# Keys and the heads' output transposed by DMA, and the attention step reordered, in a gated-slot-attention and feed-forward kernel on eight cores

**Trace summary.** How to read it: one execution, slowest core, us unless ns; L and a number is a source line. 1 busy time by engine, 2 the same in 40 slices (tenths; PEclk the granted TensorE clock), 3 DMA queues, 4 the chain that set the end, 5 groups by cost and what they waited for, 6 DMA issues and landing times.

```text
span 1537.4 us, 25570 instructions; the slowest of 8 cores (1532.2 to 1537.4 us)
## 1 busy us (share of the span) xinstructions
PE 1484.7 (97%) x8288; PEld 725.2 (47%) x8448; DVE 706.0 (46%) x1383; ACT 566.8 (37%) x1095; POOL 519.4 (34%) x817
## 2 busy tenths in 40 slices
PE   5999999999999999999999999999999999999997
PEld 2455555555555555444444444444444444444443
DVE  0155454545444446653462462552543643642632
ACT  1465555555555555541230230330320320421410
POOL 2056666666666666633201101102102002002002
PEclk9999999999999999999999999999999999999999
DMA  9925446544545456778104004012021021031001
GB/s 139 162 68 108 104 118 131 117 114 104 120 102 124 101 124 121 155 181 265 42 1 124 14 3 121 14 36 101 1 69 69 1 83 55 1 93 72 15 28 55
DMA packets 78093, 132.82 MB, mean 86 GB/s; under 512 B 45422, under 2 KB 49548, under 8 KB 76044
## 3 DMA queue, kind: packets, MB, share of 16 engines
q1 hardware_dynamic: 65292, 88.72, 20.5%
q0 software_dynamic: 12672, 42.47, 15.3%
HBM read 114.89 MB, written 50.36 MB: 107 GB/s over the span
## 4 chain that ended last, share of the span: by engine, by line
PE 92%; DVE 3%; issue 2%; ACT 1%; DMA 1%; POOL 0%; DVEq 0%; POOLq 0%; ACTq 0%
PE ps L483 28%; PE ps L660 26%; PE ps L458 14%; PE ps L503 7%; PE ps L474 6%; PE ps L441 2%; PE ps L644 2%; PE ps L466 2%; DMA wk_s<-wk 1%; PE ps L606 1%; PE ps L652 1%; PE ps L488 1%; PE ps L526 1%; DVE otm L717 1%; PE ps L598 1%
## 5 line engine op out<-in xcount | busy, mean ns | idle before, releaser
L483 PE MATMUL ps<-x1t,w 128*128 128x512 bf16 x2004 | 443.0, 379 | 5.0 <-DVE uu L702 2.3
L483 PEld LDWEIGHTS ps<-x1t,w 128*128 128x128 bf16 x2048 | 199.6, 98 | 241.8 <-issue 3.4
L893 ACT ACTIVATE sn<-ps,fwork 128x512 bf16<-128x512 f32 x256 | 175.6, 686 | 258.3 <-PE ps L483 244.2
L702 DVE SCALAR_TENSOR_TENSOR uu<-sn,fwork,ps 128x512 bf16<-128x512 bf16 x256 | 190.9, 746 | 122.2 <-ACT sn L893 122.0
L421 POOL TENSOR_TENSOR small<-small 128x1 f32<-128x1 f32 x31 | 6.0, 193 | 645.9 <-DVE yp L821 645.9
L660 PE MATMUL ps<-w,ach 128*128 128x512 bf16 x911 | 204.1, 379 | 0.9
L660 PE MATMUL ps<-w,acl 128*128 128x512 bf16 x907 | 203.6, 379 | 1.1
L997 ACT ACTIVATE junky<-yp 128x1024 bf16<-128x1024 f32 x31 | 32.8, 1057 | 406.3 <-DVE yp L821 393.4
L821 DVE SCALAR_TENSOR_TENSOR yp<-ps,xr 128x512 f32<-128x512 f32 x64 | 41.7, 689 | 257.5 <-PE ps L660 218.7
L660 PEld LDWEIGHTS ps<-w,acl 128*128 128x128 bf16 x928 | 90.8, 98 | 109.4
L660 PEld LDWEIGHTS ps<-w,ach 128*128 128x128 bf16 x928 | 90.7, 98 | 109.6
(11 more groups left out here) (130 smaller groups left out, 1622.0 us busy)
## 6 DMA issues: line engine op xcount, KB each, us to landing
xres<-x SPq DMA_DIRECT2D x32, 512.0 KB, 5.6
x1f_scr<-x1f SPq DMA_DIRECT2D x32, 512.0 KB, 3.5
xr<-x1f_scr SPq DMA_DIRECT2D x32, 512.0 KB, 3.3
y<-yp SPq DMA_DIRECT2D x31, 512.0 KB, 2.8
xc<-xt POOLq DMA_DIRECT2D x8, 1024.0 KB, 11.2
x1b_scr<-x1f POOLq DMA_DIRECT2D x32, 256.0 KB, 6.7
w2b_scr<-w POOLq DMA_DIRECT2D x16, 512.0 KB, 8.5
w<-w POOLq DMA_DIRECT2D x16, 512.0 KB, 11.4
```

What stands on the lines that cost most here:

```text
L483: k = mm(out[:], w1[f // 8][:, f % 8, dc, :], x1t[:, dc, :], start=dc == 0, stop=dc == 7)
L702: v.scalar_tensor_tensor(uu[m % 2][:], sn[m % 2][:], CC[:, f:f + 1], ps[bank[n]][:], ALU.mult, ALU.add).then_inc(S["dv_u"], 1)
L893: act(sn[m % 2][:], src[:], AF.Sin, scale=0.1, bias=BS[:, f:f + 1]).then_inc(S["ac_fill"], 1)
```

**Starting point.**

- time, median of 3 runs: 1539.92 us (1539.53 to 1801.55)
- profiled execution, its time: 1538.89 us
- its span, slowest core: 1537.4 us (cores: 1532.2 to 1537.4)
- TensorE busy: 1484.7 us, 97%
- VectorE, ScalarE, GpSimd busy: 706.0, 566.8, 519.4 us
- TensorE's share of the chain that ended last: 92%
- granted TensorE clock, mean of each core: 0.995 to 0.998

**Task.**

```python
B, T, D, H, K, V, M, D_FF = 16, 2048, 1024, 4, 256, 256, 64, 4096
q = silu(x @ Wq); k = silu(x @ Wk); v = x @ Wv          # (b, t, H, 256)
f = log_sigmoid(x @ Wf) / 8; s = 1 - exp(f)             # (b, t, H, 64)
def step((hk, hv), t):
    hk = hk * exp(f_t) + k_t[..., :, None] * s_t[..., None, :]
    p = softmax(einsum('bhk,bhkm->bhm', q_t * K**-0.5, hk))
    hv = hv * exp(f_t)[..., None] + s_t[..., :, None] * v_t[..., None, :]
    return (hk, hv), einsum('bhm,bhmv->bhv', p, hv)
o = scan(step)
o = o * rsqrt(mean(o * o, -1) + 1e-5) * g_norm_w
x = layernorm(x + o.reshape(b, t, H * V) @ Wo)
hidden = x @ W1 + b1
act = relu(hidden + (cos(th) * w_re + sin(th) * w_im) * w_im * sin(th + 0.1 * hidden) * 0.1)
y = layernorm(x + act @ W2 + b2)
```

**Patch.** From unit 4 on the keys of a unit are transposed by a DMA of SyncE's queue from SBUF to SBUF, issued two units ahead into one of four buffers; units 0 to 3 keep the transposes on TensorE. The keys lie unit by unit in SBUF for it. The normalised output of the heads is transposed by such a DMA in every unit, so TensorE's transposes of it and VectorE's copy of them are gone. The norm of unit u's output now stands at the end of VectorE's step u, Wo's product of unit u - 1 at the end of TensorE's step u, and the residual, the statistics and the norm of x1 of unit u - 2 in step u. The gates' product stands before the transposes T, and the filler products f[2] and f[3] fill the places behind T and W. The last units' W1 products use other PSUM banks.

```diff
-    kf = [at("kf%d" % i, 92 + 16 * i, [128, 8, 512], BF16) for i in range(2)]
+    kf = [at("kf%d" % i, 92 + 16 * i, [128, 4, 8, 128], BF16) for i in range(2)]
...
-    ktm = at("ktm", 148, [128, D], BF16)
+    ktm = [at("ktm%d" % i, kb, [128, 8, 128], BF16) for i, kb in enumerate((148, 199, 201, 203))]
...
-            return qk if u % 4 == 3 else [qk[0], ("v", u + 1, 1), qk[1], qk[2]]
+            return [qk[0], ("v", u + 1, 1), qk[1], qk[2]]
...
-            return [("z", u + 1), ("v", u + 1, 0),
-                    ("v", u + 1, 1) if u % 4 == 3 else qk_item(u // 4 + 1, 4 * (u % 4) + 3)]
+            return [("z", u + 1), ("v", u + 1, 0), qk_item(u // 4 + 1, 4 * (u % 4) + 3)]
...
+    KD = 4
+    kt_uses = {u: sum(1 for w in range(KD, u + 1) if w % 4 == u % 4 and has_update(w)) for u in range(NU)}
...
+            def key_transpose(u):
+                if u % 4 == 0:
+                    e.wait_ge(S["ac_fill"], idx[("k", u // 4, 7)] + 1)
+                e.wait_ge(S["pe_D"], updates_before(u - 3))
+                e.dma_start(out=ktm[u % 4][:], in_=kf[u // 4 % 2][:, u % 4].rearrange("p f t -> p (f t)"),
+                            transpose=True).then_inc(S["d_kT%d" % (u % 4)], 16)
+            def out_transpose(u):
+                e.wait_ge(S["dv_on"], 4 * u + 4)
+                if u >= 1:
+                    e.wait_ge(S["pe_A"], u)
+                e.dma_start(out=ofm[:], in_=otm[:].rearrange("p r h f -> p (r h f)"), transpose=True
+                            ).then_inc(S["d_oT"], 16)
...
+                if KD <= u + 2 < NU and has_update(u + 2):
+                    key_transpose(u + 2)
                 if u + 1 < NU and has_update(u + 1):
                     decay(u + 1)
-                if u >= 1:
-                    e.wait_ge(S["po_x1f"], u)
-                    e.dma_start(out=x1f_h.ap()[(u - 1) * 128:u * 128, :], in_=x1f[:]).then_inc(S["d_sxf"], 16)
...
+                if u >= 2:
+                    store_x1(u - 2)
+                out_transpose(u)
...
-                e.wait_ge(S["dv_Z"], u + 1)
-                e.tensor_tensor(sml[:, 36:40], sml[:, 4:8], sml[:, 4:8], ALU.mult).then_inc(S["po_zz"], 1)
-                e.wait_ge(S["po_zz"], 2 * u + 1)
-                e.tensor_scalar(sml[:, 8:12], sml[:, 36:40], 256.0 * EPS, 0.0, ALU.mult, ALU.add).then_inc(S["po_zz"], 1)
-                if u + 1 < NU:
-                    gate_P(u + 1)
                 if has_update(u):
                     n = updates_before(u)
                     e.wait_ge(S["dv_hkT"], n + 1)
@@ -385,6 +410,19 @@
                                     .broadcast_to([128, 4, 2, 64]), ALU.mult).then_inc(S["po_hkc"], 1)
                     e.wait_ge(S["po_hkc"], n + 1)
                     e.tensor_copy(hkb[:], hkc[:].rearrange("p h a m -> p (h a) m")).then_inc(S["po_hkb"], 1)
+                    e.wait_ge(S["dv_hv"], n + 1)
+                    e.wait_ge(S["d_ebc%d" % (u % 2)], 16 * eb_uses[u])
+                    e.tensor_tensor(hvb[(u + 1) % 2][:], hvt[:], ebc[u % 2][:].rearrange("p (r a) -> p r a", a=1)
+                                    .broadcast_to([128, 2, 256]), ALU.mult).then_inc(S["po_hvb"], 1)
+                e.wait_ge(S["dv_Z"], u + 1)
+                e.tensor_tensor(sml[:, 36:40], sml[:, 4:8], sml[:, 4:8], ALU.mult).then_inc(S["po_zz"], 1)
+                e.wait_ge(S["po_zz"], 2 * u + 1)
+                e.tensor_scalar(sml[:, 8:12], sml[:, 36:40], 256.0 * EPS, 0.0, ALU.mult, ALU.add).then_inc(S["po_zz"], 1)
+                if u >= 2:
+                    x1_stats(u - 2)
+                    x1_norm(u - 2)
+                if u + 1 < NU:
+                    gate_P(u + 1)
...
-                    x1_stats(u - 1)
-                    x1_norm(u - 1)
+            x1_stats(NU - 2)
+            x1_norm(NU - 2)
...
-            def out_transpose(u):
-                e.wait_ge(S["dv_on"], 4 * u + 4)
-                for i in range(8):
-                    k = tr(psb[2][:, i * 128:(i + 1) * 128], otm[:, i // 4, i // 2 % 2, (i % 2) * 128:(i % 2) * 128 + 128],
-                           i == 0, i == 7)
-                k.then_inc(S["pe_oT"], 1)
             def out_product(u):
-                e.wait_ge(S["dv_oTe"], u + 1)
+                e.wait_ge(S["d_oT"], 16 * (u + 1))
...
-                if has_update(u):
+                if u < KD:
                     if u >= 2:
-                        e.wait_ge(S["dv_res"], 2 * (u - 1))
+                        e.wait_ge(S["dv_res"], 2 * (u - 1) - 1)
                     for i in range(8):
-                        k = tr(psb[4][:, i * 128:(i + 1) * 128], k_[:, i, t0:t0 + 128], i == 0, i == 7)
+                        k = tr(psb[4][:, i * 128:(i + 1) * 128], k_[:, u % 4, i, :], i == 0, i == 7)
                     k.then_inc(S["pe_kT"], 1)
                 product(f[0])
...
-                    e.wait_ge(S["dv_kt"], updates_before(u) + 1)
+                    if u < KD:
+                        e.wait_ge(S["dv_kt"], u + 1)
+                    else:
+                        e.wait_ge(S["d_kT%d" % (u % 4)], 16 * kt_uses[u])
+                        e.wait_ge(S["dv_res"], 2 * (u - 1) - 1)
...
-                               ktm[:, (2 * h + kc) * 128:(2 * h + kc + 1) * 128],
...
+                    if u >= 2:
+                        e.wait_ge(S["dv_res"], 2 * (u - 1))
...
                     k.then_inc(S["pe_D"], 1)
                 product(m[0])
...
                 product(m[1])
-                if u >= 1:
-                    out_transpose(u - 1)
-                if f[1] is not None:
-                    product(f[1])
+                product(f[1])
+                if u + 1 < NU:
+                    if u >= 1:
+                        e.wait_ge(S["dv_on"], 4 * u)
+                    gates(u + 1)
                 e.wait_ge(S["dv_p2"], u + 1)
                 for i in range(4):
                     k = tr(psb[3][:, i * 128:(i + 1) * 128],
                            (p2 if i < 2 else pp[u % 2])[:, (i % 2) * 128:(i % 2) * 128 + 128], i == 0, i == 3)
                 k.then_inc(S["pe_T"], 1)
-                if u >= 1:
-                    if has_update(u):
-                        e.wait_ge(S["dv_hv"], updates_before(u) + 1)
-                    out_product(u - 1)
-                if u + 1 < NU:
-                    gates(u + 1)
+                product(f[2])
                 e.wait_ge(S["dv_PP"], u + 1)
                 for pr in range(2):
@@ -587,10 +615,13 @@
                                pt[hh * 64:hh * 64 + 64, 256 + pr * 128:256 + (pr + 1) * 128],
                                pt[hh * 64:hh * 64 + 64, pr * 128:(pr + 1) * 128], start=True, stop=True)
                 k.then_inc(S["pe_W"], 1)
-                product(f[2])
+                if f[3] is not None:
+                    product(f[3])
...
+                if u >= 1:
+                    e.wait_ge(S["dv_on"], 4 * u)
...
-                if f[3] is not None:
-                    product(f[3])
                 if m[2] is not None:
                     product(m[2])
-            for f in range(18, 22):
+                if u >= 1:
+                    if has_update(u):
+                        e.wait_ge(S["dv_hkT"], updates_before(u) + 1)
+                        e.wait_ge(S["dv_hv"], updates_before(u) + 1)
+                    elif u + 1 < NU:
+                        e.wait_ge(S["dv_res"], 2 * (u - 1))
+                    else:
+                        e.wait_ge(S["dv_u"], w1_no(0, 13) + 1)
+                    out_product(u - 1)
+            for f in range(18, 26):
                 product(("w1", 0, f))
-            out_transpose(NU - 1)
-            for f in range(22, 25):
...
+            e.wait_ge(S["dv_res"], 2 * (NU - 1))
             out_product(NU - 1)
-            for f in range(25, 32):
+            for f in range(26, 32):
...
-                    v.wait_ge(S["pe_oT"], u)
+                    v.wait_ge(S["d_oT"], 16 * u)
...
-            def evict_oT(u):
-                v.wait_ge(S["pe_oT"], u + 1)
-                v.tensor_copy(ofm[:].rearrange("p a t -> p (a t)"), psb[2][:]).then_inc(S["dv_oTe"], 1)
-            def residual(u):
...
+            def residual(u, half):
...
-                if upd:
-                    v.wait_ge(S["pe_kT"], nup + 1)
-                    v.tensor_copy(ktm[:], psb[4][:]).then_inc(S["dv_kt"], 1)
-                if u >= 4:
-                    normalise_out(u - 1)
-                for it in tails[4] + tails[0]:
+                if u >= 2:
+                    residual(u - 2, 0)
+                    residual(u - 2, 1)
+                if u < KD:
+                    v.wait_ge(S["pe_kT"], u + 1)
+                    v.tensor_copy(ktm[u % 4][:].rearrange("p f t -> p (f t)"), psb[4][:]).then_inc(S["dv_kt"], 1)
...
-                if 1 <= u < 4:
-                    normalise_out(u - 1)
...
-                    evict_oT(u - 1)
...
-                if u >= 1:
-                    residual(u - 1)
...
+                normalise_out(u)
+            for half in range(2):
```

(149 more changed lines are left out.)

**Outcome.** Slower: a run takes 2.5% more time than it did.

The changed kernel takes 1578.73 us (median) against 1540.38 us for the one before: a ratio of 1.0254, 95% interval 1.0241 to 1.0267. It is slower by 2.5%, where 1520 us was forecast. Some executions run longer, with the cores of one or both dies at a lower granted clock: medians are over all executions of a kernel, ratios and profiles leave these out.

A forecast was written before the change was run, and what follows sets the result against it. TensorE was taken to bound the kernel: 25.5 us of transposes and about 3 us of waits for the normalised output and its copy saved, less 8 us of new waits, gives 20 us less, 1520 us (1511 to 1542).

The forecast's parts named there:

- TensorE's gain: Heads' output and keys: transposes leave TensorE in 58 sets of eight, 0.44 us each, saving 25.5 us.
- 8 us for new waits: All small new waits (units 0 to 3, gates, residual ahead of logits, norm at step's end) together cost 8 us.
- the later chain of norms: Norms now done later in the step order: claimed to have a step of slack; no size of its own.
- the missing filler between W and O: Units 0 to 3: no filler left between W and O, perhaps 1 us of wait each.
- The transposes by DMA: Keys' and output's DMA transposes, two a step: about 2 to 4 us each, should stay off the path.
- The strongest way to the other side: SBUF transposes far slower or output's landing late: 2 us wait in 32 steps, 1584 us; slower by over 2%: 0.08.

**Why the prediction was wrong.**

**The main cause.** The reordering put the norm of the heads' output at the end of VectorE's step, ahead of the next unit's mask, where it waits for a factor that GpSimd computes. From unit 4 on this closed a loop through GpSimd and VectorE that is longer than TensorE's work in a step. hk's update starts GpSimd's step; in its queue x1's norm of 3.8 us now stands ahead of the factor; VectorE waits for the factor, 7.6 us in a step on average, and only behind the output's norm come the mask, the residual, the logits and the next update. The step went from 18.90 to 19.67 us, where TensorE alone would need 18.01 us. In the slowest core the steps of units 4 to 28 took 474.4 us instead of 454.6 and those of units 28 to 31 64.4 instead of 60.3, 23.9 us together. The other 17.3 us were lost in the steps of units 0 to 4, 79.0 instead of 61.7 us, where the output's norm also stands ahead of the mask and TensorE has less filler; there the wait begins before GpSimd has computed any norm of x1. That is 41.2 us in all, against 40.5 us between the spans. With the output's norm behind the next unit's logits, and nothing else changed, most of both went: the step was 18.46 us, the first steps took 67.1 us and the kernel 1539.72 us. With x1's norm cut to a quarter of its columns (3.8 to 1.2 us), but for the first unit's, the loop alone went: the step was 18.01 us, the first steps still took 77.8 us, and the kernel 1531.57 us. With x1's norm moved behind the factor instead, the residual waited for it, and the kernel took 1691.99 us.

**TensorE's gain was sized rightly and was there.** Forecast were 0.44 us for each set of eight transposes, 25.5 us in all. With the keys alone by DMA in the old order the step fell from 18.90 to 18.46 us, and with both by DMA and the loop shortened to 18.01 us. In the changed kernel it became idle time: with the output's transposes put back on TensorE and the new order kept, the step was 19.68 us.

**The step that failed: 8 us for new waits.** The prediction gave a few tenths of a us in a step for the gates, the residual and the output's norm, and argued that VectorE and GpSimd were half to two thirds busy and that the later chain of norms had a step of slack. Without any new wait its sum comes to 1540 - 28.5 = 1511.5 us; measured were 1578.7 us, so the new waits, and the lower clock that came with them, cost 67 us where 8 were allowed. Busy shares say nothing of a loop. The rows for it could be read before the change: x1's norm of 3.8 us in GpSimd's queue, the factor's operation of 1.0 us and the output's norm of 1.65 us stood one behind the other but off the path, as the factor came before x1's norm. What was not asked of each moved operation is which queue it stands in, what now stands ahead of it, and whether the chain returns to its own start.

**The first steps.** About 1 us for each of units 0 to 3 was allowed, for the missing filler between W and O. That wait measured 3.4 us in four steps, near the forecast. Not seen was that the keys of units 2 and 3, still transposed on TensorE, must wait for the residual behind the delayed norm: 9.2 us in two steps, and 5.0 us more for one mask. The mask's wait and the first 3.0 of the 9.2 us come in units 1 and 2, before GpSimd's first norm of x1, so they are no part of the loop through it; they come from the output's norm ahead of the mask. With that norm moved behind the logits the mask's wait was gone and the keys' was 3.1 us, and these steps fell from 79.0 to 67.1 us. The stretch from 60 to 148 us also ran at a mean granted clock of 0.90, where before it was 1.00. The Trainium skill says in "Perfetto Trace Analysis", section "Matmul Optimizations", that the matmul engine scales its power with its use, so matmuls should come back to back. The trace agrees: TensorE was busy for 70 of these 88 us, and for 82.5 us before.

**The transposes by DMA, forecast at 2 to 4 us each and off the path, landed in 6.3 and 6.5 us.** For the measured 2.5% this was no cause: with 32 of them gone the kernel took 1.0282 times the time of before, and with all of them kept and the output's norm moved alone 0.999 times. Where the loop is out of the way it counts. With the keys alone by DMA, cores without an odd step ended at 1526 us and core 4 at 1535.1 us, where the decay's row came 8.9 us after its issue in one step of 25.8 us (which transfer held it back was not shown); the kernel as a whole gained nothing (1.0025, 0.9995 to 1.0055). With the output's norm behind the next unit's logits, unit 30's transpose was issued 2.1 us ahead of W2's first loads, 4 MB, and Wo's product waited up to 6.3 us for it. With the last unit's output besides transposed on TensorE, the core that waited 5.8 us had a granted clock of 0.83 over those 20 us, a mix of 1.2 and 2.4 GHz, and ended 13.5 us behind the core that waited 1.1 us; the latter's clock stayed at 1.00. Only 5.9 of the 13.5 us lie in the part with this wait. That the loads make the transpose late, and that the wait costs these 5.9 us, was not shown, since that run moved the wrong unit's transpose and changed nothing (1537.91 us).

**The strongest way to the other side** was named as slow or late DMA transposes, with 2 us of wait in each of 32 steps and 1584 us. The measured 1578.73 us is near it by chance: between 148 and 640 us TensorE of the slowest core did not wait for such a transpose.

**What to carry to other kernels.**

When operations are reordered on several engines, follow one period around: from a state update through each engine's queue, in its order, with each duration, back to the same update. If that sum exceeds the bounding engine's work in a period, it is the new period, however idle the engines in it look. Time freed on the bounding engine is worth nothing until the loop is shorter than what is left of its work, and where the cores meet a late DMA in different steps, the slowest of eight sets the time.

Follow steps with little filler by themselves, as the first ones here: four of them lost 17.3 us, the next twenty-four 19.8 us.

**What the hardware showed that was not expected.**

A DMA transpose of 256 KB from SBUF to SBUF landed in 6.3 to 6.5 us at the median, nearly as long as one of 1 MB from DRAM (8.0 us before, 6.3 us after), and in 9.7 us where the keys alone went by DMA. Its issue held SyncE's queue for 1.2 to 6.1 us. The Trainium skill, in "VectorE: DVE Perf Modes", section "The three transpose paths", has 390 ns for a 128x128 bf16 transpose on TensorE and 1309 ns by DMA. Estimates for eight from these figures are 8 x 0.390 = 3.1 us and 8 x 1.309 = 10.5 us. Here eight on TensorE took 0.44 us together in the trace before, and eight by one DMA 6.3 us in the trace after: both less than eight times the page's figure, and TensorE's by far.
